# Four transformer blocks on eight cores: level 2's orders within a round, one product moved to another PSUM bank, and one operation of the norm that reads PSUM

**Profiler page.** The page is one execution under the profiler, slowest core; times in us unless marked ns, Lnnn a source line. Parts: engine busy times, 40 slices in busy tenths (PEclk is TensorE's granted clock), DMA queues, the critical chain, the costliest instruction groups (busy, mean ns, idle before and its releaser), DMA issues. The chain is left out here.

```text
span 549.8 us, 15034 instructions; the slowest of 8 cores (541.4 to 549.8 us)
## 1 busy us (share of the span) xinstructions
PE 470.5 (86%) x5978; PEld 327.0 (59%) x5978; DVE 377.5 (69%) x892; ACT 313.2 (57%) x671; POOL 176.1 (32%) x166
## 2 busy tenths in 40 slices
PE   7997569887776799999898899989989888798996
PEld 4896256664652466656565575655656575465665
DVE  4755767676358577887887867777686744757873
ACT  2643323564444376767767787687867834544432
POOL 1540325012003351624526145162441601432430
PEclk8999769999988999999999999999999989899999
DMA  8952080100020610151025007015200100769800
GB/s 218 265 180 64 10 244 11 22 11 2 20 83 15 212 35 9 31 207 43 25 82 172 11 22 241 9 31 199 51 22 12 40 4 11 220 204 289 272 2 11
DMA packets 29270, 49.62 MB, mean 90 GB/s; under 512 B 4752, under 2 KB 22032, under 8 KB 28304
## 3 DMA queue, kind: packets, MB, share of 16 engines
q1 hardware_dynamic: 28928, 48.52, 29.1%
q10 hardware_dynamic: 272, 0.13, 0.1%
HBM read 35.82 MB, written 6.42 MB: 77 GB/s over the span
## 5 line engine op out<-in xcount | busy, mean ns | idle before, releaser
L1092 POOL TENSOR_TENSOR s_cs<-s_cs,s_sn 128x512 f32<-128x512 f32 x56 | 70.7, 1271 | 179.9 <-DVE s_sn L1162 179.9
L1101 POOL TENSOR_TENSOR s_qn<-s_cs,s_rn 128x512 f32<-128x512 f32 x52 | 54.7, 1062 | 35.6 <-DVE s_rn L1180 35.6
L988 ACT ACTIVATE s_sq<-psum 128x512 f32<-128x512 f32 x56 | 33.4, 596 | 42.6 <-PE psum L802 42.4
L802 PE MATMUL psum<-l_wqkv,s_ya 128*128 128x512 f32 x84 | 47.5, 665 | 9.8 <-DVE s_sn L1162 6.6
L1158 DVE TENSOR_TENSOR s_cs<-psum,s_tab 128x512 f32<-128x512 f32 x56 | 38.4, 685 | 12.4 <-ACT s_sq L988 12.3
L802 PE MATMUL psum<-s_wqkv,s_ya 128*128 128x512 f32 x84 | 44.1, 618 | 2.6 <-DVE s_sn L1162 2.2
L791 PE MATMUL psum<-pack_first,s_qn 128*128 128x128 f32 x224 | 36.3, 286 | 11.3 <-POOL s_qn L1101 9.4
L1044 ACT ACTIVATE s_va<-psum 64x256 f32<-64x256 f32 x96 | 36.4, 379 | 13.2 <-PE psum L802 12.3
L1078 ACT ACT_TABLE_LOAD x32 | 41.1, 1283 | 0.6
L1173 DVE TENSOR_REDUCE s_ss<-s_sq 128x8 f32<-128x512 f32 x56 | 36.7, 679 | 2.0 <-ACT s_sq L988 1.1
L1162 DVE TENSOR_TENSOR s_sn<-psum,s_tab 128x512 f32<-128x512 f32 x56 | 38.1, 680 | 0.0
(11 more groups left out here) (413 smaller groups left out, 1144.6 us busy)
## 6 DMA issues: line engine op xcount, KB each, us to landing
rel_d<-s_raw SPq DMA_DIRECT2D x8, 768.0 KB, 4.8
s_vb<-s_va SPq DMA_DIRECT2D x72, 65.0 KB, 2.0
l_wqkv<-in_l_wqkv SPq DMA_DIRECT2D x3, 1536.0 KB, 10.4
s_wqkv<-in_l_wqkv SPq DMA_DIRECT2D x3, 1536.0 KB, 8.7
s_rel<-rel_d SPq DMA_DIRECT2D x8, 512.0 KB, 5.1
s_w<-in_l_w SPq DMA_DIRECT2D x8, 384.0 KB, 8.8
s_wo<-in_l_wo SPq DMA_DIRECT2D x6, 512.0 KB, 8.6
s_expert_weights<-in_l_wg SPq DMA_DIRECT2D x8, 192.0 KB, 5.5
```

The source lines that it names most:

```text
L802: pe.matmul(wide_bank(kind, u), ya[:, tile(s)], wqkv[(s // 2) % 2][:, cols(i * U + g, BANK)], start=True, stop=True).then_inc(sem(done), 1)
L988: act.activation(sq[:, kind, :], wide_bank(("q", "k")[kind], u), ACT.Square).then_inc(sem(("q_squared", "k_squared")[kind]), 1)
L1092: engine.tensor_tensor(cs[:, kind, u % 3, :], cs[:, kind, u % 3, :], sn[:, kind, u % 2, :], ALU.add).then_inc(sem(("q_sum", "k_sum")[kind] ...
L1101: engine.tensor_tensor(qn[:, kind, u % 2, :].rearrange("p (h d) -> p h d", h=8), cs[:, kind, u % 3, :].rearrange("p (h d) -> p h d", h=8), ...
```

**Timings so far.**

| What | us |
|---|---|
| median of 3 runs (552.2 to 558.18) | 553.05 |
| the profiled execution | 551.67 |
| its span on the slowest core | 549.8 |
| level 2 in that span, from the first projection to the end of its last round | 164.9 to 463.6 |
| ten rounds, from the new stream of stage 0 to that of stage 10 | 213.55 to 443.27 |

**Reference program.**

```
for each of 6 layers:
    q, k, v = split(shift(x) @ Wqkv)            # 16 heads of 64, so 1024 columns each
    q, k = l2norm(q) * qs, l2norm(k) * ks
    q = q * cos * scale + rotate_half(q) * sin * scale
    k = k * cos / scale + rotate_half(k) * sin / scale
    sim = (q @ k.T) * 8, masked to this window of 32 tokens and the one before
    x = x + (softmax(sim) @ v) @ Wo
    h = layernorm(shift(x)) * g + b             # (x - mu) / sqrt(var + eps)
    a, gate = split(h @ W1 + b1)
    x = x + (a * gelu(gate)) @ W2 + b2
```

**Patch.** Three edits, all in `local_stack` and its table.

1. The table `TWO_UNITS` is written anew, with four ticks in place of ten. Each engine has the same tasks per round, in another order. The scores of unit b (`scores:pb`) and the transposes of unit a's probabilities (`probs:pa`) go from the end of a round to the start of the next, in TensorE's list. The queries and keys of unit b swap places, and `rotate_q:b` comes after `after_attention` in DVE's list. The side work has its steps after ticks 0, 1 and 2 of each round, three per round as before.
2. In level 2 the values of unit b are no longer one of the products that share the two wide banks. They go to bank SCORES+1, once `less_top:pb` has read the scores there, and the next `scores` of a unit a waits until both units' values have been copied.
3. The third operation of `norm` writes PSUM in place of `hn`, and the fourth reads PSUM and writes `hn`. Both levels use it.

```diff
 TWO_UNITS = (
-    {"tensor": "weigh:pa q:a probs:pb k:a weigh:pb turn_out:pa",
...
-    {"tensor": "turn_out:pb k:b v:b out:p turn_q:a centre:p",
...
+    {"tensor": "scores:pb q:a probs:pa k:a weigh:pa probs:pb v:a weigh:pb turn_out:pa k:b q:b "
+               "turn_out:pb v:b out:p",
+     "scalar": "square_q:a exps:pa square_k:a exps:pb keep_v:a keep_out:pa unit_scale:a square_k:b "
+               "keep_out:pb square_q:b keep_v:b unit_scale:b",
+     "vector": "rotate_q:a normal:pa rotate_k:a norms_q:a norms_k:a normal:pb refine:a rotate_k:b "
+               "norms_q:b norms_k:b after_attention:p rotate_q:b",
+     "gpsimd": ""},
...
-    wide = [task for task in in_order if task[0] in ("q", "k", "v", "gate", "up", "down")]
+    by_scores = [("v", u) for u in range(1, N, 2)] if level == "l2" else []
+    wide = [task for task in in_order if task[0] in ("q", "k", "v", "gate", "up", "down") and task not in by_scores]
...
     def wide_at(kind, i):
+        if (kind, i) in by_scores:
+            return SCORES + 1
         return WIDE + wide.index((kind, i)) % 2
...
             def wide_free(kind, i):
+                if (kind, i) in by_scores:
+                    if i >= 2:
+                        pe.wait_ge(sem("less_top"), U * (i // U))
+                    return
...
                 fill("scores", u, SCORES)
+                if by_scores and u % U == 0:
+                    pe.wait_ge(sem("v"), u + U)
...
-                dve.scalar_tensor_tensor(hn[:, :], narrow_product, -3.0, rough[:, :], ALU.add,
+                dve.scalar_tensor_tensor(narrow_product, narrow_product, -3.0, rough[:, :], ALU.add,
                                          ALU.mult).then_inc(sem("normed"), 1)
                 dve.wait_ge(sem("normed"), 2 * s + 1)
-                dve.tensor_scalar(hn[:, :], hn[:, :], -0.5, wcols[:, (s // 2) % 2, 2 * NIC + 2:2 * NIC + 3], ALU.mult,
+                dve.tensor_scalar(hn[:, :], narrow_product, -0.5, wcols[:, (s // 2) % 2, 2 * NIC + 2:2 * NIC + 3], ALU.mult,
                                   ALU.add).then_inc(sem("normed"), 1)
...
-            "pace": paced(6, 0.8, 8, 0.3),
+            "pace": lambda tick: int(tick >= 1 and tick % len(TWO_UNITS) < 3),
```

More of the change, by code:

```diff
@@ L520 @@
+    {"tensor": "centre:p turn_q:a var:p turn_k:a",
+     "scalar": "norm_square:p keep_q:a norm_scale:p keep_k:a",
+     "vector": "refine:b norm:p",
+     "gpsimd": "unit_q:pb unit_k:pb add_k:a add_q:a unit_q:a add_k:b unit_k:a"},
+    {"tensor": "scores:a turn_q:b gate:p up:p",
+     "scalar": "gelu_set:p keep_q:b gelu:p keep_k:b exp_set:p",
+     "vector": "less_top:a hidden:p",
      "gpsimd": "add_q:b"},
-    {"tensor": "v:a q:b",
-     "scalar": "square_k:b",
-     "vector": "",
+    {"tensor": "turn_k:b down:p",
+     "scalar": "",
+     "vector": "after_mlp:p less_top:b",
```

**Effect.** Run time went down by 2.7%.

The changed kernel takes a median of **539.24 us** (four runs, 535.62 to 541.16) against 552.62 (four runs, 551.3 to 558.18): ratio 0.973, 95% interval 0.968 to 0.978. The profiled execution took 539.75 us. Predicted were 534.5, between 526 and 545. Ratios, and the "median core" further down, leave out runs in which the cores of a die are slowed together at a lower clock, so the medians over all runs beside them can lie further apart or closer.

The account below looks back on a forecast made before the run. TensorE was taken to set the round, its idle time being all the ten rounds could give. 13.5 + 4.5 + 0.5 = 18.5 us less than 551.67 gives 533.2; with the median 1.4 above, 534.5 us was predicted, range 526 to 545.

Parts of the forecast that it names:

- the forecast's own 530 to 538: Whole kernel: the main case, around the predicted median of 534.5 us; chance 0.50.
- new waits eat half: Rival: `refine:b` 0.7 us later than walked delays `turn_q:b` and `gate` each round; about 543 us, chance 0.23.
- The ten rounds: Level 2, new stream of stage 0 to stage 10: idle time 1.86 to about 0.5 a round, 13.5 us less.
- walk in full: Rival: TensorE also regains 0.1 to 0.15 us per stop; rounds of 21.1, 528 us, chance 0.13.
- The walk itself: One round of the new lists timed from `scores:pb` at 0; the next `scores:pb` starts at 21.0 us.
- The waits: Ten rounds: `s_hn` ahead of `gate` and `s_sp` ahead of `probs` go; `turn_k:a` newly waits for `s_qT`, about 0.3 each.
- `refine:b` held by `add_q:b`: Each round: `refine:b` falls into POOL's `add_q:b`, so `turn_q:b` starts at 17.3, leaving 0.1 us idle.
- what would have shown the prediction wrong: Signs: wait over 0.5 for `s_qn` or `s_ya`, TensorE busy over 21.5 a round, or clock below 1.00 in the rounds.
- The entry: Level 2 before the ten rounds, 48.65 us: new stream at 209 instead of 213.5, 4.5 us less, between 1 and 6.
- The drain: End of level 2, 443.27 to 463.60: `scores:pb` replaces `probs:pa` in the chain; 0.5 us less.
- The norm: `norm` gets 0.3 us shorter, guarding only slack before `gate`: entered as 0; without that slack 0.3 a round, 3 us.
- Slower: Rival: `keep_out:pb` slips behind `unit_scale:a` and `square_k:b`, delaying `out` and its chain; 561 us at 2.9, chance 0.05.

Follow-up runs that it names:

- bank_only: The kernel before, with only the values of unit b moved to bank SCORES+1; 554.44 us, ratio 0.990.
- no_bank_no_loads: orders_no_bank, with only one partition of 128 of the weights of layers 2 to 5 loaded; 564.7 us.
- fills: The changed kernel, with 52 products that nothing reads added in round 0 ahead of three waits; 547.23 us, ratio 0.982.
- norm_only: The kernel before, with only the norm edit (third operation writes PSUM, fourth reads it); 560.18 us, ratio 0.999.
- orders_no_bank: The changed kernel, with the values of unit b back in the two wide banks; 561.26 us, ratio 1.013.
- side_later: The changed kernel, with the side steps of round 0 after ticks 2 and 3, behind `scores:a`; 541.45 us, ratio 0.970.
- loads_spread: The changed kernel, with each weight load of layers 2 to 5 in three pieces; 540.53 us, ratio 0.973.

**Why the prediction was right, and where it was wrong.**

- **The time** lies inside the range, but beside the forecast's own 530 to 538: 539.24 is in what I called "new waits eat half" (538 to 547.5), but that rival's mechanism did not happen. The rounds gave more than the forecast, the entry nothing, and in the profiled execution the slowest core stood further from the others (8.9 us above the median core, 2.4 before).
- **The ten rounds** (13.5 less forecast, 17.8 measured). TensorE's idle time was right: 0.5 us a round forecast, 0.55 measured. What failed is "its busy time stays 21.12": it fell to 20.57. I had written under the rival "walk in full" that a stop adds 0.1 to 0.15 us to the product before it, and then kept the busy time whole. The walk itself, built from distances between starts, had the next `scores:pb` at 21.0, and the rounds took 21.1 on the mean; the sum put 21.6 in its place. On core 0 the waits went from 43 in the ten rounds to 19 and the busy time fell by 5.4, about 0.2 for each wait gone; in bank_only it fell by 2.7 with 37 waits left, and in no_bank_no_loads by 3.9 with 25 left, though the idle time there rose to 21.2. So busy time goes with the number of stops rather than with their length, but not at one price for each, and no run measured it apart. The term of the sum was mis-sized by 4.3 us.
- **The waits.** `s_hn` ahead of `gate` and `s_sp` ahead of `probs` went, and `turn_k:a` waits for `s_qT`, 0.2 each, as said. That `refine:b` held by `add_q:b` would cost no more than 0.1 held too: `s_qn` costs 0.11 a round. Of what would have shown the prediction wrong, one sign came, on one core: a clock of 0.93 in core 1's round 4.
- **The entry** (4.5 less forecast, nothing measured) is the step that failed, twice over. First its base: I took core 5, whose entry of 48.65 us held a disturbance. The trace of before shows `weigh` standing still there for 1.37 us, "issue", just ahead of `q:a` at 190.78, and 3.4 us at the low level after it. Counted as in the earlier trace rows, core 0 had 45.2, and core 6, with 2.51 us of the same wait, 49.4. I read that stall as part of the order and counted its going as a gain. Second, the walk put `scores:a` 2 us later and asked only who is late, not what 4.6 us of idle time do to the clock. With fills, the clock at 1.00 and the issue wait taken off, the entry takes 44.0 us, 1.85 less than core 0 of before; counted as in the earlier trace rows that is 43.4, and the walk gave 44.15. So the walk's end was near for a kernel that keeps its clock, and 3.4 of the 4.5 were in the base (48.65 against 45.2).
- **The drain** (0.5 less forecast): within the spread of the cores.
- **The norm** entered at 0 and was 0 in the changed kernel. The price without slack, 3 us, shows in norm_only as 2.6 off the wait of `gate`, and 1.2 of it came through. The Trainium skill's rule from "SBUF — State Buffer" (section "Who interferes with whom") fits: 0.652 us beside POOL against 0.29 without, an end just behind that of POOL's operation each time, and 0.35 from PSUM in both cases. The cost of a PSUM source, which I estimated with the Trainium skill's "VectorE: DVE Perf Modes" (section "The TRN2 errata") as 0.13 us, measures 0.06 (0.351 against 0.286 to 0.290 with POOL idle).
- **The slowest core.** I took its distance from the others as given. On the median core the sum was right to 0.2 us, and that was luck: two errors of 4.3 and about 5 stand against each other; the remaining 5 us of the metric are stalls and low clock that hit one core or two.
- **Slower**, by way of `keep_out:pb`, did not happen. (Its limits of 1.9 and 2.3 us are reckoned from the walk's round of 21.1; from the sum's 21.6 they are 1.4 and 1.8.) A slower kernel was near all the same: orders_no_bank is 1.3% slower, mostly by a mechanism that I did not have, code blocks behind the weights.

The best version tried is the change itself; side_later and loads_spread have the same ratio within the interval (0.970 and 0.973), and neither is shown to be faster.

**What to carry to other kernels.**

Before you cost a stretch, compare it on all cores, and look for "issue" waits and low clock in it: what only one core shows is not there to be won by an order. A change of order is costed by what it does to the idle time *and* to the busy time beside it, since TensorE's busy time fell with its stops, and a few us of idle time in a thin stretch can cost the clock. When TensorE shows "issue" waits, count its matmuls and weight loads up to each: waits that all stand a multiple of 256 apart are waits for code. When they come while weights move, try the kernel without the loads before you blame the order. And look at an operation's single rows, with the neighbour engine's beside them, before you take its mean duration for its cost.

**What was not expected of the hardware.**

- TensorE's code comes in blocks of 16,384 bytes, one every 4 to 14 us in the rounds (4.5 to 10.8 on core 0 of the change), and each "issue" wait over 0.3 us in entry and rounds of the 14 traces, 230 in all, stands a multiple of 256 matmuls and weight loads from the others (to within 2) and ends 1.1 to 1.8 us after a block's arrival. In round 4 of the orders without the bank the next came 11 to 14 us after the last with 3 MB of weights moving (up to 327 GB/s in the change), and TensorE stood still for 3.1 to 7.2 us; without the weights 8 us, and 1.2 at most.
- 52 small products added in round 0 (with the side steps later) removed the stretch of 6.8 us or more at 1.2 GHz there, and stalls of 1.1 to 4.1 us stood in round 2, 50 us later. That they came by moving the blocks' ends against the loads is argued, not shown.
- A `tensor_scalar` of 128x128 from SBUF takes 0.29 us with POOL idle. Beside POOL's `tensor_tensor` of two SBUF operands it ends 0.08 to 0.09 us behind POOL's operation, which made 0.32, 0.65 or 1.15 us by when it began; from PSUM it takes 0.35 with either.
